# Bias by accumulating DMAs, later weight checks, and a new order of small work in a gated attention and FFN kernel

### Which function is being tuned?

```python
def fake_quant(x, scale, zp):              # scale 8/255, zp 128, clipped to 0..255
    q = jnp.clip(jnp.round(x / scale + zp), 0, 255)
    return (q - zp) * scale

# x (2, 512, 1024), ctx (2, 1024, 1024), weight (1024, 1024), bias (1024,), float32
x = x + tanh(g_xattn) * matmul(fake_quant(layernorm(x)), fake_quant(ctx))
x = x + tanh(g_ffn) * (einsum('bsi,oi->bso', layernorm(x), weight * weight_scale) + bias)
```

### What does the change do?

- The bias is no longer added by GpSimd's tensor_tensor: GpSimd issues a DMA that adds bias_g to the tile's rows in y. The stores of tiles 0 to 2, and the additions of the second product of tiles 3 to 7, wait for that DMA.
- check_w moves in VectorE's program: 0 and 1 from behind the low row of tile 3 and between the low rows of tiles 4 and 5 to behind the statistics of tile 6, the last ones behind the low row of tile 7.
- ScalarE quantises x of tiles 1 and 2 too (tile 3 it did before); VectorE in turn copies xT of tiles 0 and 1 and quantises the last context block of batch 0.
- The TensorE transposes of y of tiles 1 and 2 stand inside the second product of the tile before, ahead of its last quarter.
- GpSimd casts six weight blocks instead of five, ScalarE two instead of three. The order of several small steps changes, as the diff shows.

```diff
...
     NH = D // HB
     KH = KT // NH
     EPS = 1e-5
-    POOL_W = (0, 1, 4, 5, 7)
-    ACT_W = (2, 3, 6)
+    POOL_W = (0, 1, 3, 4, 6, 7)
+    ACT_W = (2, 5)
+    CTX_BY_DVE = (KT - 1,)
     FIRST_BY_DMA = TPB - 1
     LATE_BIAS = 3
     SLOTS = 4
...
             def store(t):
                 if t < LATE_BIAS:
-                    sp.wait_ge(late_bias, t + 1)
+                    sp.wait_ge(bias_in_y[t], 16)
                 else:
                     sp.wait_ge(out_ready, t + 1)
                 sp.dma_start(out_rows[t], y[:, t, :]).then_inc(out_written, 16)
...
-            def add_late_bias(t):
-                pool.wait_ge(out_ready, t + 1)
-                nc.gpsimd.tensor_tensor(y[:, t, :], y[:, t, :], bias_g[:, :], ALU.add).then_inc(late_bias, 1)
-
             def add_bias(t):
-                pool.wait_ge(norm_ready, norm_count(t))
-                nc.gpsimd.tensor_tensor(y[:, t, :], y[:, t, :], bias_g[:, :], ALU.add).then_inc(y_bias_ready, 1)
+                if t < LATE_BIAS:
+                    pool.wait_ge(out_ready, t + 1)
+                else:
+                    pool.wait_ge(norm_ready, norm_count(t))
+                pool.dma_start(y[:, t, :], bias_g[:, :], accum_op=ALU.add).then_inc(bias_in_y[t], 16)
             units()
             x_root(0)
...
             x_root(1)
             centre_ctx(0, 0)
             centre_ctx(0, 1)
+            x_root(2)
             centre_ctx(0, 2)
-            x_root(2)
             centre_ctx(0, 3)
+            x_root(3)
             centre_ctx(0, 4)
             centre_ctx(0, 5)
-            x_root(3)
             centre_ctx(0, 6)
             cast_w(0)
             cast_w(1)
             y_root(0)
+            cast_w(3)
             cast_w(4)
-            cast_w(5)
             y_root(1)
+            cast_w(6)
             cast_w(7)
             pool.wait_ge(att_done, TPB)
+            y_root(2)
             centre_ctx(1, 0)
-            y_root(2)
             centre_ctx(1, 1)
+            centre_ctx(1, 2)
             y_root(3)
-            centre_ctx(1, 2)
             centre_ctx(1, 3)
+            centre_ctx(1, 4)
             x_root(4)
-            centre_ctx(1, 4)
-            centre_ctx(1, 5)
+            for k in range(5, KT):
+                centre_ctx(1, k)
             pool.wait_ge(bias_in, 16)
             nc.gpsimd.tensor_scalar(bias_g[:, :], bias_g[:, :], tanh_g[:, 1:2], 1.0, ALU.mult,
                                     ALU.mult).then_inc(bias_ready, 1)
-            centre_ctx(1, 6)
-            centre_ctx(1, 7)
             x_root(5)
             x_root(6)
             pool.wait_ge(bias_ready, 1)
-            add_late_bias(0)
-            add_late_bias(1)
+            add_bias(0)
+            add_bias(1)
+            add_bias(2)
             x_root(7)
             y_root(4)
-            add_late_bias(2)
+            add_bias(3)
             y_root(5)
-            add_bias(3)
             add_bias(4)
             add_bias(5)
             y_root(6)
...
             def quantise_x(t):
                 act.wait_ge(x_delta_ready, t + 1)
-                act.wait_ge(x_q_ready, t - 1)
+                if t > 1:
+                    act.wait_ge(x_q_ready, t - 1)
                 nc.scalar.activation(x_u8[:, t % 2, :], y[:, t, :], ACT.Identity, bias=x_delta[:, t:t + 1],
                                      scale=x_alpha[:, t:t + 1]).then_inc(x_u8_act, 1)
...
             act.wait_ge(quant_ready, 1)
             quantise_ctx(0, 0)
-            keep_xT(0)
             quantise_ctx(0, 1)
+            quantise_x(1)
             quantise_ctx(0, 2)
             quantise_ctx(0, 3)
-            keep_xT(1)
+            quantise_x(2)
             quantise_ctx(0, 4)
             quantise_ctx(0, 5)
             quantise_ctx(0, 6)
-            quantise_ctx(0, 7)
             quantise_x(3)
             keep_xT(3)
             cast_w(2)
-            cast_w(3)
             normalise(0)
+            cast_w(5)
             keep_high(0)
-            cast_w(6)
             normalise(1)
             quantise_ctx(1, 0)
             quantise_ctx(1, 1)
...
             keep_high(1)
             quantise_ctx(1, 3)
             normalise(3)
+            high_row(3)
             quantise_ctx(1, 4)
-            high_row(3)
             quantise_ctx(1, 5)
             quantise_x(4)
             keep_high(2)
...
                                         ALU.add).then_inc(x_u8_dve, 1)
             def centre_x(t):
-                if t < 3:
-                    dve.wait_ge(x_u8_dve, t + 1)
+                if t == 0:
+                    dve.wait_ge(x_u8_dve, 1)
                 else:
-                    dve.wait_ge(x_u8_act, t - 2)
+                    dve.wait_ge(x_u8_act, t)
                 if t - 2 >= TPB:
                     dve.wait_ge(aT_in[t - 2], 16)
                 elif t > 1:
                     dve.wait_ge(xT_ready, t - 1)
                 nc.vector.tensor_scalar(x_q[:, t % 2, :], x_u8[:, t % 2, :], zero1, None, ALU.subtract).then_inc(x_q_ready, 1)
+
+            def keep_xT(t):
+                dve.wait_ge(xT_ready, t + 1)
+                nc.vector.tensor_copy(aT[:, t % SLOTS, :, :].rearrange("p k m -> p (k m)"),
+                                      xT_bank[:, t % 2, :]).then_inc(aT_dve, 1)
             def add_attention(t, bank):
                 dve.wait_ge(att_done, t + 1)
...
             def add_ffn(t):
                 if t >= LATE_BIAS:
-                    dve.wait_ge(y_bias_ready, t - LATE_BIAS + 1)
+                    dve.wait_ge(bias_in_y[t], 16)
                 dve.wait_ge(ffn_done, t + 1)
                 nc.vector.scalar_tensor_tensor(out=y[:, t, :], in0=ffn_banks[t % 2][:, :], scalar=ffn_unit[:, :],
                                                in1=y[:, t, :], op0=ALU.mult, op1=ALU.add).then_inc(out_ready, 1)
...
             def add_last_ffn(part):
                 cols, bank = last_parts[part]
                 if part == 0:
-                    dve.wait_ge(y_bias_ready, NT - LATE_BIAS)
+                    dve.wait_ge(bias_in_y[NT - 1], 16)
                 dve.wait_ge(ffn_done, NT + part)
                 nc.vector.scalar_tensor_tensor(out=y[:, NT - 1, cols], in0=bank, scalar=ffn_unit[:, :],
                                                in1=y[:, NT - 1, cols], op0=ALU.mult, op1=ALU.add).then_inc(out_ready, 1)
...
             quantise_x(0)
             centre_x(0)
             x_statistics(1)
+            keep_xT(0)
             x_shift(1)
-            quantise_x(1)
+            x_statistics(2)
             centre_x(1)
-            x_statistics(2)
             x_shift(2)
-            quantise_x(2)
+            keep_xT(1)
+            x_statistics(3)
             centre_x(2)
-            x_statistics(3)
-            dve.wait_ge(xT_ready, 3)
-            nc.vector.tensor_copy(aT[:, 2, :, :].rearrange("p k m -> p (k m)"), xT_bank[:, 0, :]).then_inc(aT_dve, 1)
             x_shift(3)
-            dve.wait_ge(ctx_u8_ready, KT)
-            nc.vector.tensor_scalar(ctx_q[:, KT - 1, :], ctx_u8[:, KT - 1, :], zero2, None,
+            keep_xT(2)
+            last = KT - 1
+            dve.wait_ge(ctx_in[last], 16)
+            nc.vector.tensor_scalar(ctx_u8[:, last, :], ctx_raw[:, last, :], inv2[:, :], zero2, ALU.mult,
+                                    ALU.add).then_inc(ctx_u8_dve, 1)
+            dve.wait_ge(ctx_u8_dve, 1)
+            nc.vector.tensor_scalar(ctx_q[:, last, :], ctx_u8[:, last, :], zero2, None,
                                     ALU.subtract).then_inc(ctx_q_dve, 1)
             centre_x(3)
...
             y_statistics(2)
             add_attention(3, att_bank)
             y_statistics(3)
+            keep_low(1)
             add_ffn(0)
-            keep_low(1)
             x_statistics(4)
+            x_shift(4)
             low_row(3)
-            x_shift(4)
-            check_w(0)
+            keep_low(2)
             add_ffn(1)
-            keep_low(2)
             centre_x(4)
             x_statistics(5)
+            x_statistics(6)
             x_shift(5)
-            x_statistics(6)
+            add_ffn(2)
             centre_x(5)
-            add_ffn(2)
             x_shift(6)
             x_statistics(7)
-            centre_x(6)
             add_attention(4, att_banks[0])
             y_statistics(4)
-            x_shift(7)
+            centre_x(6)
             add_attention(5, att_banks[1])
             y_statistics(5)
+            x_shift(7)
             low_row(4)
+            add_ffn(3)
             centre_x(7)
-            check_w(1)
-            add_ffn(3)
             low_row(5)
-            check_w(2)
             add_attention(6, att_banks[0])
             y_statistics(6)
-            check_w(3)
+            check_w(0)
+            check_w(1)
             low_row(6)
             add_ffn(4)
-            check_w(4)
+            check_w(2)
             add_attention(7, att_banks[1])
             y_statistics(7)
             check_zeros()
+            check_w(3)
             low_row(7)
+            add_ffn(5)
```

(58 more changed lines are left out.)

### What does the profiler show before the change?

The page is one execution under the profiler, slowest core; times in us unless marked ns, Lnnn a source line. Parts: engine busy times, 40 slices in busy tenths (PEclk is TensorE's granted clock), DMA queues, the critical chain, the costliest instruction groups (busy, mean ns, idle before and its releaser), DMA issues.

```text
span 120.4 us, 1633 instructions
## 1 busy us (share of the span) xinstructions
PE 103.1 (86%) x575; PEld 52.9 (44%) x580; DVE 91.0 (76%) x142; ACT 50.2 (42%) x47; POOL 63.1 (52%) x65
## 2 busy tenths in 40 slices
PE   3995886999999599699999999399999999339990
PEld 3994623344544344444444444134444444113560
DVE  0687979998498886996999889999809953994221
ACT  4028899448596998664120657000070016000000
POOL 3315977956808757864893699990453026100000
PEclk9999999999999999999999999959999999955898
DMA  3999999999999994604223904996004800573131
GB/s 100 264 386 422 415 410 407 410 408 411 410 404 412 407 411 134 128 1 87 48 42 74 361 8 86 224 256 217 0 0 87 261 0 0 114 238 135 45 131 44
DMA packets 21272, 25.27 MB, mean 210 GB/s; under 512 B 15632, under 2 KB 15888, under 8 KB 21264
## 3 DMA queue, kind: packets, MB, share of 16 engines
q1 hardware_dynamic: 21120, 25.17, 61.9%
q10 hardware_dynamic: 144, 0.00, 0.1%
HBM read 17.31 MB, written 4.19 MB: 179 GB/s over the span
## 4 chain that ended last, share of the span: by engine, by line
DVE 38%; PE 21%; ACT 13%; issue 12%; POOL 8%; DMA 5%; DVEq 0%; ACTq 0%; POOLq 0%
DVE x_q L508 7%; PE ffn_bank L812 7%; DVE x_stats L471 6%; PE ffn_bank L766 6%; DVE w_differs L578 6%; ACT norm L406 4%; DVE split L547 4%; POOL ctx_q L294 3%; DVE y L514 3%; PE att_bank L747 3%; ACT ctx_u L381 3%; DMA n_lo<-split 3%; DVE x_u L496 3%; ACT split L422 3%; DMA y<-x 3%
## 5 line engine op out<-in xcount | busy, mean ns | idle before, releaser
L294 POOL TENSOR_SCALAR ctx_q<-ctx_u,nzero 128x1024 bf16<-128x1024 uint8 x15 | 19.0, 1275 | 6.4 <-ACT ctx_u L381 6.4
L381 ACT ACTIVATE ctx_u<-ctx_raw,par,inv 128x1024 uint8<-128x1024 f32 x16 | 19.6, 1238 | 4.7 <-DMA ctx_raw<-ctx_kv 4.5
L406 ACT ACTIVATE norm<-y,y_beta,y_alpha 128x1024 f32<-128x1024 f32 (+1 forms) x9 | 10.2, 1143 | 25.3 <-POOL y_beta L289 25.3
L766 PE MATMUL spare_bank<-w,n_hi 128*128 128x512 f16 x64 | 16.3, 411 | 3.4 <-DMA n_hi<-split 2.0
L747 PE MATMUL att_bank<-ctx_q,aT 128*128 128x512 bf16 x61 | 15.0, 379 | 2.1 <-POOL ctx_q L294 1.8
L547 DVE TENSOR_TENSOR split<-norm,split 128x1024 f16<-128x1024 f32 x5 | 9.6, 1918 | 8.0 <-ACT split L422 8.0
L308 POOL TENSOR_TENSOR y<-y,bias_g 128x1024 f32<-128x1024 f32 x5 | 14.1, 2833 | 2.7 <-ACT norm L406 2.7
L578 DVE SCALAR_TENSOR_TENSOR w_differs<-w,w_raw 128x1024 uint8<-128x1024 f16 x8 | 14.7, 1845 | 0.0
L766 PE MATMUL spare_bank<-w,n_lo 128*128 128x512 f16 x64 | 14.6, 379 | 0.0
L286 POOL TENSOR_TENSOR y_alpha<-y_var,neg_half 128x1 f32<-128x1 f32 x8 | 5.3, 667 | 17.3 <-DVE y_var L518 17.2
L471 DVE BATCH_NORM_STATS2 x_stats<-y 128x6 f32<-128x512 f32 x16 | 10.3, 679 | 3.8 <-DMA y<-x 3.8
(11 more groups left out here) (70 smaller groups left out, 140.9 us busy)
## 6 DMA issues: line engine op xcount, KB each, us to landing
ctx_raw<-ctx_kv SPq DMA_DIRECT2D x16, 512.0 KB, 13.9
w_raw<-w_t SPq DMA_DIRECT2D x8, 512.0 KB, 16.3
y<-x SPq DMA_DIRECT2D x7, 512.0 KB, 15.8
out<-y SPq DMA_DIRECT2D x7, 512.0 KB, 2.9
y<-x SPq DMA_DIRECT2D x2, 256.0 KB, 3.1
bias_g<-bias SPq DMA_DIRECT2D x1, 512.0 KB, 15.6
out<-y SPq DMA_DIRECT2D x1, 256.0 KB, 2.0
out<-y SPq DMA_DIRECT2D x2, 128.0 KB, 1.9
```

The lines of the kernel that those rows point to most:

```text
L294: nc.gpsimd.tensor_scalar(ctx_q[:, k, :], ctx_u8[:, k, :], nzero2[:, :], 1.0, ALU.add, ALU.mult).then_inc(ctx_q_pool, 1)
L381: nc.scalar.activation(ctx_u8[:, k, :], ctx_raw[:, k, :], ACT.Identity, bias=zero2, scale=inv2[:, :]).then_inc(ctx_u8_ready, 1)
L406: nc.scalar.activation(norm[:, t % 2, cols], y[:, t, cols], ACT.Identity, bias=y_beta[:, t:t + 1], scale=y_alpha[:, t:t + 1]).then_inc(nor ...
L766: return nc.tensor.matmul(bank[:, half(h)], rows[:, t % SLOTS, k, :], w16[:, k, half(h)], start=(rows is n_hi and k == 0), stop=(rows is n ...
```

### How fast was the old version?

| quantity | before |
|---|---|
| median of 3 runs | 121.08 us (120.24 to 121.93) |
| profiled execution, its own time | 122.25 us |
| profiled execution, span of the trace | 120.4 us |
| TensorE busy (matmul) | 103.1 us, 86% |
| VectorE busy | 91.0 us, 76% |
| GpSimd busy | 63.1 us, 52% |
| ScalarE busy | 50.2 us, 42% |
| store of 512 KB (out<-y), issue to landing | 2.9 us |
| DMA transpose, issue to landing | 3.0 us (aT), 3.2 us (n_hi, n_lo) |

### What did the forecast say?

TensorE was taken to bound the kernel behind the first tiles, with gains in its gaps and slow clock. An earlier last product (1.0 us) and its clock (2.8 us) took 3.8 us off 121.08: 117.2 us, range 113.5 to 121.2.

### Faster or slower?

The edit cost 7.7% of the run time.

The changed kernel took 130.54 us (129.71 to 130.76, 4 runs), the kernel before 121.13 us beside it. The ratio is 1.0766 with a 95% interval of 1.0677 to 1.0855: slower by 7.7%. Ratios here leave disturbed runs out and medians do not, so the two can differ by about a per cent.

The account below looks back on a forecast made before the run.

Parts of the forecast that it names:

- aT of tile 5 lands near 62 us: Attention of tile 5: centre_x(5) behind add_ffn(2) gives back most of the early gain; start about where it was before.
- strongest way to no gain: Accumulating DMAs take twice 2.9 us or slow the transposes; add_ffn(3) waits, x_q of tile 7 comes 4 us later: 121.3 us.
- the product of tile 4 starts 2.8 us later: Around tile 4: x_q of tile 7 near 75 us delays n_hi, product near 80.2 us, clock down again.
- about 1.4 us from the TensorE transposes of y inside the products: Second products of tiles 1 and 2: ScalarE's copy overlaps the last quarter of the product before, about 1.4 us gained.
- the end gains: Last product: n_lo near 103 us, start 1.0 us earlier, full clock 2.8 us; together 3.8 us.

### Why was the prediction wrong?

The forecast was 117.2 us, in a range of 113.5 to 121.2 us; the kernel took 130.54 us, against 121.13 us before.

**The main cause of the slower kernel is the bias additions by accumulating DMAs.** With the bias added by GpSimd's tensor_tensor and two VectorE steps put back where they stood (x_shift(7) ahead of add_attention(5), centre_x(7) ahead of add_ffn(3)) the rest of the change took 115.7 us, against 121.4 us for the kernel before beside it. The same kernel with the accumulating DMAs took 128.8 us: 13.1 us more. Put into the kernel before with nothing else changed, the DMAs made it 2.9% slower.

How they cost: each of the eight took 3.17 us of all 16 DMA engines (19.7% of the 128.7 us span, over eight). The DMA transposes, on which TensorE waits, share those engines. The transpose of aT for tile 5 (its x, turned for the first product), issued 2 us behind the first of three such additions, landed in 10.03 us; with the bias on GpSimd it landed in 3.04 us. Attention 5 waited 8.77 us for it and then ran at half clock for a while, 5.44 us instead of 3.6. In the changed kernel attention 5 started 6.2 us later than in the same kernel with the bias on GpSimd, and that is nearly the whole of the 6.5 us by which the two times differ (130.5 and 124.0 us).

The Trainium skill, page "DMA: Bandwidth & Descriptors", section "Issuing engines are not separate DMA queues", says that DMAs started by ScalarE, SyncE or GpSimd run on the same 16 engines and interleave; the trace agrees, with 3.0 us to landing turned into 10.0. The Trainium skill, same page, section "Anatomy of one DMA — SWDGE (gpsimd) path", gives 2.0 us plus the bytes over 436 GB/s for a DMA from GpSimd, which would be 3.2 us for 512 KB as an estimate; plain copies landed in 3.6 us at the median, but the accumulating ones in 6.6 us, up to 11.6 us.

**The second cause is the order of two VectorE steps**, x_shift(7), the offset with which x of tile 7 is quantised, and centre_x(7), which makes its x_q. With the bias on GpSimd, the new order took 124.0 us and the old order of these two steps 115.7 us: 8.3 us. ScalarE quantises x of tile 7 ahead of normalising tile 4, so x_shift(7) behind y_statistics(5) holds back the rows of tile 4 (that step came at 71.0 us instead of 65.2); and n_hi of tile 4 is queued on SyncE behind the transpose of x_q of tile 7, so centre_x(7) behind add_ffn(3) holds it again (78.3 us instead of 70.7). Not all of the 8.3 us need be the order: attention 5 waited 2.63 us in both kernels, ran 5.30 us at a lowered clock in the first and 3.61 us in the second, and why the clock fell in one alone stays open. What each of the two steps costs by itself was not measured. With the accumulating DMAs in place the same two steps cost only 1.7 us (130.5 and 128.8 us): both causes hold the same transpose of n_hi for tile 4, so they do not add. Together they cost 14.8 us (130.5 and 115.7 us), and without them the change makes the kernel 4.4% faster.

Point by point:

- Said: aT of tile 5 lands near 62 us, about where attention 5 started before, and the sum has no term for the accumulating DMAs. This step failed. With the bias on GpSimd aT did land at 62.3 us; in the changed kernel it landed at 68.5 us, because the three accumulating DMAs stood against it. The forecast's own strongest way to no gain, additions of twice 2.9 us or slowed transposes, was what happened: the additions landed in 6.6 us at the median, and the transposes slowed. Its path was another, though: it had add_ffn(3) wait for its bias, and in the changed kernel that step did not wait; TensorE waited for transposes. The forecast priced the case at 4 us and took it for the unlikely one; it was worth 6.5 us in the changed kernel, and 13.1 us with the two VectorE steps put back.
- Said: the product of tile 4 starts 2.8 us later by the new order. The mechanism was right, the size was off: with the bias on GpSimd it started at 84.8 us instead of 77.5, 7.3 us later. Part of that excess is attention 5, which began at 62.5 us at a lowered clock. The low row of tile 4 and centre_x(7) ran beside GpSimd's additions there and took 2.42 and 1.64 us. The forecast took x_shift(7) only as a delay of x_q of tile 7; that it holds the rows of tile 4 too, by way of ScalarE, it left out.
- Said: about 1.4 us from the TensorE transposes of y inside the products. The product of tile 2 did start 1.78 us earlier, but 1.30 us of that was there at the product of tile 0 (31.43 instead of 32.73 us), from the start of the kernel, which the forecast left out. The two waits fell only from 1.31 and 1.19 us to 1.00 and 1.03, since the copy of ScalarE is what they wait for.
- Said: the end gains, by a low row without GpSimd beside it, no wait for n_lo and a full clock. The numbers came out so: the low row of tile 7 took 1.23 us instead of 2.41, the last product waited 0.17 us instead of 3.76, and its first 32 matmuls took 5.36 us instead of 7.97. Part of this looks like luck, as TensorE came late and VectorE had time: with the bias on GpSimd and the two steps put back, TensorE on time and a low row of 2.40 us, the last product waited 2.11 us again, and its 32 matmuls still took 5.36 us. The gain could not pay for the 13.4 us that the product of tile 4 came later. The forecast's sum is also off by about 0.1 us here: 7.97 less 5.3 us is 2.7 us, not 2.8.

Why accumulation takes 2.3 times the engine time of a plain copy was not tried further; that it does was shown by copying the same bytes from the same queue without it (1.40 us each instead of 3.17, and the kernel at 123.6 us).

### What carries over to other kernels?

Before moving work from an engine to a DMA, list the DMAs that the critical path waits for in that stretch: a transpose of 3 us that meets three accumulations of 3.2 us of engine time each becomes one of 10 us, however idle the page shows the DMA row before. Moving the accumulations to another moment moved the wait and kept 128.7 us. And follow each reordered step of an in-order engine through the queues behind it: a step of 0.3 us put behind another tile's statistics cost, with its neighbour, most of 8.3 us.

### What did the runs show of the hardware?

An accumulating DMA of 512 KB from SBUF to SBUF took 3.17 us of all 16 engines, a plain one 1.40 us. With the DMA row full of accumulations and transposes, only 188 to 194 GB/s moved. A plain copy took GpSimd 0.60 us to issue at the median, an accumulating one 0.90 us. The fastest kernel kept the full granted clock through nearly the whole span: TensorE waited 2.63 us ahead of attention 5 and 2.11 us ahead of its last product without losing it. Behind the same 2.63 us another kernel lost it (5.30 us instead of 3.61 for attention 5).
